# Transformer block with causal and sliding-window attention: causal score matmuls in 32-column quarters of the array, heads side by side

## The edit

- In causal layers the first pass takes blocks of 32 queries, and the four heads of a group run as four matmuls in the four 32-column quarters of the array, so that the partitions hold 4 heads x 32 queries. Each block stops at its own diagonal. In the first half two blocks share one unit, in the second half each block is a unit; every unit holds two banks. A mask covers 32 columns (64 for the shorter block of two).
- In causal layers the second pass splits the 128 keys of each matmul into four matmuls of 32 keys, one in each quarter.
- The maxima then lie per head and block, so their rows go to the stacked queries in four DMAs of one head each in causal layers, instead of one.
- In sliding layers the first-pass mask covers the outer two thirds of the 96 keys of a block.
- The scheduler's cost figures are adapted, it has a fourth set of weights for the last layer, all weights are new, and one more condition each stands in front of the second pass (in the scheduler) and of the splitting of the maxima (a wait on VectorE).

```diff
-    dict(turn=-0.43, ahead0=-0.31, ahead1=0.83, lead0=1.56, lead1=1.46, late=0.46, Q=-0.18, q=0.52, S=-3.7,
...
+    dict(turn=3.58, ahead0=1.9, ahead1=1.47, lead0=-8.08, lead1=0.4, late=3.49, Q=0.74, q=0.59, S=-1.46, E=0.77,
...
-            self.a_units = [[u for i in range(4 * hf, 4 * hf + 4) for u in self.units(i, self.a_width(i))]
+            self.a_units = [[(i, b, 2 - hf) for i in range(4 * hf, 4 * hf + 4) for b in range(0, 4, 2 - hf)]
                             for hf in range(2)]
...
-        return P * (i + 1) if self.causal else REACH
+        i, b, n = unit
+        return P * i + 32 * (b + n) if self.causal else REACH
...
-        return e[0] == "V" or e[0] == "A" and not self.causal
+        return e[0] in "AV" or e[0] == "B" and self.causal
...
-                "N": [("DVE", 0.38, 0.15)], "T": [("PE", 0.12, 0.2), ("DVE", 0.28, 0.05), ("SP", 0.6, 2.3)],
+                "N": [("DVE", 0.38, 0.15)], "T": [("PE", 0.12, 0.2), ("DVE", 0.28, 0.05), ("SP", 2.4 if self.causal else 0.6, 2.3)],
...
-        if kind == "A" and not self.causal:
+        if kind == "A":
             return 2
...
-            return [[(("T", sg), 2), (("E", sg % 4 // 2), 0)], older, []][step]
+            begun = [(("V", self.key_tiles[m][0], self.keys[self.key_tiles[m][0] // 4][0]), 0)] if m >= 0 else []
+            return [[(("T", sg), 2), (("E", sg % 4 // 2), 0)] + begun, older, []][step]
...
+                        if n:
+                            dve.wait_ge(peak_lo, n)
                         dve.tensor_copy(peak_h[:], peak[:, sg % 2, 0, :]).then_inc(peak_cut, 1)
...
+                if plan.causal:
+                    for m in range(n):
+                        block = P * i + 32 * (b + m)
+                        psum = flat_of(a, e) if n == 1 else pair_of(a, e)[:, m, :]
+                        for c in range(0, w, 512):
+                            d = min(512, w - c)
+                            for h in range(HG):
+                                head = HG * (g % 2) + h
+                                pe.matmul(psum[32 * h:32 * h + 32, c:c + d],
+                                          queries[0:SP_ROWS, head, block - HALF * hf:block - HALF * hf + 32],
+                                          keys[0:SP_ROWS, head, W + c:W + c + d],
+                                          start=True, stop=False, skip_group_check=True)
+                        masked = 64 if n == 2 and m == 0 else 32
+                        for h in range(HG):
+                            last = pe.matmul(psum[32 * h:32 * h + 32, w - masked:w], ident_b[:, 32 * h:32 * h + 32],
+                                             mask_a[0][:, 32 * h:32 * h + masked], start=False, stop=True,
+                                             skip_group_check=True)
...
                         for b in range(4):
...
+                            dst = pair_of(a, e)[32 * b:32 * b + 32, t, 0:HG * w]
+                            dst = dst.rearrange("p (h s c) -> p h s c", h=HG, s=3)[:, :, 0:3:2, :]
+                            ends = mask_a[1][:, 32 * b:32 * b + w].rearrange("p (s c) -> p s c", s=3)[:, 0:3:2, :]
+                            last = pe.matmul(dst, ident_b[:, 32 * b:32 * b + 32],
+                                             ends[:, None, :, :].to_broadcast([P, HG, 2, 32]), start=False, stop=True,
+                                             skip_group_check=True)
...
+                    these = queries[:, head, q0 - HALF * hf:q1 - HALF * hf]
+                    if plan.causal:
+                        for b in range(4):
+                            last = pe.matmul(psum[32 * b:32 * b + 32, per * n:per * n + w],
+                                             keys[:, head, first_key + 32 * b:first_key + 32 * b + 32], these,
+                                             start=(per * n % 512 == 0), stop=True, skip_group_check=True)
...
-                        sp.dma_start(q_st[physical(a, g // 2)][hf][SP_ROWS:MAX_ROWS, HG * (g % 2):HG * (g % 2) + HG, :],
-                                     peak_b[:, sg % 2, :]).then_inc(peak_rows[sg % 2], 16)
+                        heads = q_st[physical(a, g // 2)][hf][SP_ROWS:MAX_ROWS, HG * (g % 2):HG * (g % 2) + HG, :]
+                        if plan.causal:
+                            for h in range(HG):
+                                sp.dma_start(heads[:, h, :].rearrange("r (b q) -> r b q", q=32),
+                                             peak_b[:, sg % 2, 32 * h:32 * h + 32]).then_inc(peak_rows[sg % 2], 16)
+                        else:
+                            sp.dma_start(heads, peak_b[:, sg % 2, :]).then_inc(peak_rows[sg % 2], 16)
```

More of the change, by code:

```diff
@@ L67 @@
[L67 to L76, removed]
+    dict(turn=3.58, ahead0=1.9, ahead1=1.47, lead0=-8.08, lead1=0.4, late=3.49, Q=0.74, q=0.59, S=-1.46, E=0.77,
+         P=-1.28, A0=3.34, A1=0.86, N0=1.99, N1=2.01, T0=3.2, T1=2.76, B0=-0.91, B1=-0.66, V0=-0.91, V1=-0.83,
+         C0=-1.39, C1=-0.68, R0=-2.79, R1=-0.47, M0=2.55, M1=-2.31, H0=-2.39, H1=2.84, K0=-1.26, K1=0.52, O=-1.95,
+         Y=-2.47, W=-0.84, Z=1.1, L=0.89, G=-2.07, I=-3.28, J=-0.55, D=-1.77, Ua=0, Uc=0, Ub=0, Ud=0, Ue=0, Uf=0,
+         Ug=0, F=0.75, x=-5.28, g=0.87, i=-0.66, j=3.03, w=-0.92, k=0.6, X=-0.16),
@@ new lines @@
+    dict(turn=-0.88, ahead0=1.03, ahead1=2.04, lead0=1.42, lead1=2.1, late=-1.43, Q=-1.55, q=-3.13, S=-3.12,
+         E=4.12, P=-1.44, A0=-1.19, A1=-2.54, N0=-3.23, N1=-2.23, T0=-0.91, T1=1.8, B0=-2.76, B1=-2.5, V0=0.27,
+         V1=-2.46, C0=-1.32, C1=0.45, R0=-2.1, R1=-1.29, M0=-3.52, M1=-2.47, H0=3.95, H1=-2.46, K0=-1.02, K1=1.62,
+         O=-1.7, Y=-4.48, W=-3.29, Z=2.68, L=-1.14, G=-3.96, I=0.33, J=-1.88, D=-1.55, Ua=0, Uc=0, Ub=0, Ud=0,
+         Ue=0, Uf=0, Ug=0, F=0.64, x=-0.35, g=-1.38, i=-1.25, j=-2.03, w=1.15, k=4.37, X=-1.18),
@@ new lines @@
+    dict(turn=2.91, ahead0=1.7, ahead1=1.6, lead0=2.5, lead1=0.15, late=-0.47, Q=0.94, q=0.84, S=0.99, E=1.23,
+         P=2.3, A0=2.84, A1=0.99, N0=1.51, N1=3.34, T0=2.4, T1=2.14, B0=-0.61, B1=-0.53, V0=-0.62, V1=-0.67,
+         C0=-1.01, C1=-0.82, R0=0.09, R1=-2.65, M0=0.27, M1=5.04, H0=-1.38, H1=-2.97, K0=-3.89, K1=0.42, O=-2.11,
+         Y=-0.42, W=-0.58, Z=-0.05, L=0.95, G=-3.19, I=3.03, J=-2.52, D=-2.21, Ua=0.13, Uc=-1.29, Ub=-1.08,
+         Ud=-0.79, Ue=-6.26, Uf=0.16, Ug=3.26, F=3.05, x=-2.45, g=6.64, i=-1.72, j=-1.81, w=-1.49, k=0.24, X=3.4),
@@ new lines @@
+    dict(turn=-0.8, ahead0=4.44, ahead1=1.26, lead0=1.8, lead1=2.24, late=0.14, Q=-1.42, q=-1.46, S=-2.51, E=3.11,
+         P=-1.55, A0=-0.89, A1=-2.13, N0=-2.91, N1=-1.99, T0=-1.37, T1=4.67, B0=-2.49, B1=-2.06, V0=-1.69,
+         V1=-1.37, C0=2.82, C1=-1.04, R0=-1, R1=-1.43, M0=-2.93, M1=-1.9, H0=0.35, H1=-1.95, K0=-0.7, K1=-2.91,
+         O=-2.46, Y=-2.95, W=-2.94, Z=1.22, L=-0.78, G=-2.83, I=-1.41, J=-1.46, D=-1.57, Ua=0, Uc=0, Ub=0, Ud=0,
+         Ue=0, Uf=0, Ug=0, F=1.07, x=1.58, g=-0.78, i=-2.71, j=6.12, w=0.17, k=0.43, X=-1.14))
@@ L103, in __init__ @@
         if self.causal:
-            self.a_units = [[u for i in range(4 * hf, 4 * hf + 4) for u in self.units(i, self.a_width(i))]
+            self.a_units = [[(i, b, 2 - hf) for i in range(4 * hf, 4 * hf + 4) for b in range(0, 4, 2 - hf)]
                             for hf in range(2)]
         else:
-            self.a_units = [[(i, 0, HG, REACH) for i in (4 * hf, 4 * hf + 2)] for hf in range(2)]
+            self.a_units = [[(i, 0, 8) for i in (4 * hf, 4 * hf + 2)] for hf in range(2)]
         self.b_units = [[u for j in self.keys[hf] for u in self.units(j, self.b_width(hf, j))]
@@ L119, in __init__ @@
         self.tail = range(12 if self.final else 6)
-        self.us, self.program, self.banks, self.fill = self.order(LIKES[2 if self.opening else 0 if self.causal else 1])
+        self.us, self.program, self.banks, self.fill = self.order(LIKES[2 if self.opening else 3 if self.final else 0 if self.causal else 1])
     def units(self, tile, width):
@@ L125, in units, with a_width @@
         return [(tile, h, per, 1024 // per) for h in range(0, HG, per)]
-    def a_width(self, i):
-        return P * (i + 1) if self.causal else REACH
+    def a_width(self, unit):
+        i, b, n = unit
+        return P * i + 32 * (b + n) if self.causal else REACH
     def queries(self, hf, j):
@@ L211, in steps @@
         if kind == "A":
[L212 to L216, removed]
+            unit = self.a_units[e[1] // 4][e[2]]
+            n, w = unit[2], self.a_width(unit)
+            masks = 32 * (2 * n - 1)
+            us = 0.01 + 0.00043 * (n * w + masks) if self.causal else 0.75
+            return [("PE", us, 0.2), ("DVE", 0.16 + 0.00104 * n * w, 0.05)]
         if kind == "B":
             j, _, heads, _ = self.b_units[e[1] // 4][e[2]]
-            w = heads * self.b_width(e[1] // 4, j)
-            return ([("PE", 0.00043 * w * (1 if self.causal else 2), 0.2), ("ACT", 0.26 + 0.00073 * w, 0.07)]
+            width = self.b_width(e[1] // 4, j)
+            w = heads * width
```

(86 more changed lines are left out.)

8 lines of the change are left out of this document (1 added, 7 removed).

## What the kernel has to compute

```python
x = x + attn_a(layernorm(x), W1, b1, Wp, bp)      # causal, 16 heads of 16
x = x + ffn(layernorm(x), w_gate, w_up, w_down)   # 256 -> 768 -> 256, silu(gate) * up
x = x + attn_b(layernorm(x), Wq, Wk, Wv, Wo, last_k_init, last_v_init)
x = x + ffn(layernorm(x), w_gate, w_up, w_down)

# attn_a
w = jnp.einsum('bhqd,bhkd->bhqk', q, k) / dk
mask = jnp.tril(jnp.ones((S, S), dtype=x.dtype))
w = jax.nn.softmax(w * mask - (1.0 - mask) * NEG_BIG, axis=-1)
a = jnp.einsum('bhqk,bhkd->bhqd', w, v)
# attn_b: window W = 64
scores = jnp.einsum('blhd,blwhd->blwh', q, k_win) * dh ** (-0.5)
attn = jax.nn.softmax(scores, axis=2)
out = jnp.einsum('blwh,blwhd->blhd', attn, v_win).reshape(b, l, d)
```

## Baseline

| what | value |
|---|---|
| time, median of 3 runs | 1326.31 us (1325.27 to 1327.34) |
| the profiled execution's own time, its span | 1328.82 us, 1327.1 us |
| TensorE matmul busy | 1233.5 us (93%), 11648 matmuls |
| VectorE, ScalarE, GpSimd busy | 860.1 us (65%), 775.9 us (58%), 417.8 us (31%) |
| row maxima of the first pass (L1028, VectorE) | 405.6 us busy, x416 |
| second-pass scores (L1470) and causal first-pass scores (L1448), TensorE | 242.4 us and 179.0 us busy |
| chain that ended last, by engine | PE 64%, ACT 10%, DVE 10%, issue 5%, SPq 5%, POOL 3%, DMA 2% |

### Its profile

How to read it: one execution, slowest core, us unless ns; L and a number is a source line. 1 busy time by engine, 2 the same in 40 slices (tenths; PEclk the granted TensorE clock), 3 DMA queues, 4 the chain that set the end, 5 groups by cost and what they waited for, 6 DMA issues and landing times.

```text
span 1327.1 us, 29244 instructions
## 1 busy us (share of the span) xinstructions
PE 1233.5 (93%) x11648; PEld 789.5 (59%) x11648; DVE 860.1 (65%) x1544; ACT 775.9 (58%) x1125; POOL 417.8 (31%) x406
## 2 busy tenths in 40 slices
PE   5999989998999999989999999999999999999988
PEld 5433458776853337866784333886687433488666
DVE  5888726556589845555659883555557988356562
ACT  4546765565654674657465567555655566755662
POOL 6612533213341213311344122441235212342132
PEclk9999999999999999999999999999999999999999
DMA  7600402634350031344343030143435203016330
GB/s 243 190 27 26 161 18 84 171 104 159 86 141 26 23 116 65 99 136 133 118 130 106 2 120 19 64 140 104 138 104 166 70 11 119 27 62 178 94 105 33
DMA packets 108967, 130.00 MB, mean 98 GB/s; under 512 B 29632, under 2 KB 89088, under 8 KB 107904
## 3 DMA queue, kind: packets, MB, share of 16 engines
q1 hardware_dynamic: 108832, 128.11, 31.9%
HBM read 46.21 MB, written 11.61 MB: 44 GB/s over the span
## 4 chain that ended last, share of the span: by engine, by line
PE 64%; ACT 10%; DVE 10%; issue 5%; SPq 5%; POOL 3%; DMA 2%; POOLq 0%; ACTq 0%; DVEq 0%
PE ring L1498 10%; PE ring L1470 9%; PE ring L1448 7%; PE ring L1538 6%; PE ring L1539 6%; DVE peak L1028 6%; ACT probs_causal L1224 6%; SPq L1743 4%; PE ring L1553 4%; PE ring L1558 3%; PE ring L1395 3%; PE ring L1361 2%; PE ring L1362 2%; PE ring L1363 2%; PE ring L1294 2%
## 5 line engine op out<-in xcount | busy, mean ns | idle before, releaser
L1028 DVE TENSOR_REDUCE peak<-ring 128x1 f32<-128x768 f32 (+8 forms) x416 | 405.6, 1012 | 83.9 <-PE ring L1395 64.5
L1224 ACT ACTIVATE probs_causal<-ring 128x1024 f32<-128x1024 f32 (+1 forms) x320 | 289.5, 938 | 174.7 <-PE ring L1470 153.2
L1470 PE MATMUL ring<-q_st,k_st 98*128 98x512 bf16 (+6 forms) x1408 | 242.4, 283 | 12.7 <-DMA q_st<-peak_b 3.4
L1448 PE MATMUL ring<-k_st,q_st 96*128 96x512 bf16 (+3 forms) x768 | 179.0, 328 | 14.8 <-DVE peak L1028 6.0
L1470 PEld LDWEIGHTS ring<-q_st,k_st 98*128 98x128 bf16 (+1 forms) x1408 | 101.8, 98 | 145.5 <-DVE peak L1028 41.0
L918 POOL TENSOR_SCALAR_AFFINE_SELECT probs_causal<-probs_causal 128x512 f32<-128x512 f32 x128 | 82.7, 648 | 306.5 <-ACT probs_causal L1224 306.3
L924 POOL TENSOR_TENSOR onf<-onf,o_hi 128x512 fp32r<-128x512 f32 x64 | 82.7, 1294 | 304.4 <-ACT o_hi L1244 304.4
L930 POOL TENSOR_TENSOR h_lo<-hid,h_hi 128x512 fp32r<-128x512 f32 x96 | 122.2, 1286 | 157.0 <-ACT h_hi L1277 156.4
L1498 PE MATMUL ring<-probs_causal,V 128*32 128x512 f32 (+3 forms) x1536 | 163.5, 501 | 4.0 <-POOL probs_causal L918 3.2
L1538 PE MATMUL ring<-xt_hi,w_gu_sb 128*128 128x512 f32 x384 | 152.1, 396 | 5.9 <-DVE xt_lo L962 5.2
L1539 PE MATMUL ring<-xt_lo,w_gu_sb 128*128 128x512 f32 x384 | 150.1, 391 | 0.0
(11 more groups left out here) (130 smaller groups left out, 2105.4 us busy)
## 6 DMA issues: line engine op xcount, KB each, us to landing
q_st<-q_part SPq DMA_DIRECT2D x192, 128.0 KB, 2.4
w_gu_sb<-img_gu SPq DMA_DIRECT2D x56, 384.0 KB, 4.5
k_st<-k_part SPq DMA_DIRECT2D x96, 144.0 KB, 2.6
k_st<-k_part SPq DMA_DIRECT2D x96, 128.0 KB, 2.4
w_qkv<-img_qkv SPq DMA_DIRECT2D x7, 1536.0 KB, 6.6
on_hi<-o_hi SPq DMA_DIRECT2D x64, 128.0 KB, 2.7
on_lo<-onf SPq DMA_DIRECT2D x64, 128.0 KB, 2.9
y<-X SPq DMA_DIRECT2D x8, 512.0 KB, 2.9
```

The costliest lines, as they stand in the source:

```text
L1028: dve.tensor_reduce(dst, scores, AX.X, ALU.max).then_inc(a_max, 1)
L1224: act.activation(block[0:rows, n % slots, h:h + heads, 0:w], heads_of(flat_of(a, e), unit, w)[0:rows], ACT.Exp).then_inc(exp_done, 1)
L1448: pe.matmul(psum[:, per * n + c:per * n + c + d], q, keys[0:SP_ROWS, head, W + c:W + c + d], start=(per * n % 512 == 0), stop=False, skip_ ...
L1470: last = pe.matmul(psum[0:rows, per * n:per * n + w], keys[:, head, first_key:first_key + rows], queries[:, head, q0 - HALF * hf:q1 - HALF ...
```

## Timing with the edit

Run time went down by 2.2%.

| | before | after |
|---|---|---|
| time, median (lowest to highest) | 1325.79 us (1324.45 to 1327.34) | 1297.37 us (1291.93 to 1298.0) |
| ratio of after to before, 95% interval | | 0.9778 (0.976 to 0.9797) |
| profiled execution's own time, its span | 1328.82 us, 1327.1 us | 1291.93 us, 1290.2 us |
| TensorE matmul busy, matmuls | 1233.5 us, 11648 | 1179.9 us, 17763 |
| VectorE busy | 860.1 us | 851.0 us |

The kernel became 2.2% faster, about 28 us.

What follows compares the result with a forecast made beforehand. TensorE was taken to lead causal attention, VectorE close behind: TensorE about -55 us, VectorE -16 us, not all arriving. Counting 7 us per causal layer (four) and 1.5 us per sliding one gave -34 us: 1292 us, range 1264 to 1319.

Steps and rivals of the forecast that it cites:

- the new scheduler weights: Whole kernel: part of the slower case, where new orders that fit badly end at 1335 us; slower had chance 0.07.
- TensorE loses 55 us and leads.: Causal attention: TensorE, busy 105.55 of 110 us, leads and VectorE's maxima follow; the change takes about 55 us from TensorE.
- Changes of array shape are 20 us.: Causal value matmuls: some 50 changes of array shape per layer, 0.1 us each, counted as 20 us of TensorE, an estimate.
- Masks give 19 us.: Causal masks on TensorE: columns fall from 65536 to 20480, which saves 19 us of at least 74.1 us busy time.
- Score columns give 9 us: Causal scores on TensorE: heads side by side trim the triangle by 20480 columns, 9 us.
- sliding masks give 7 us: Sliding layers on TensorE: masks lose 256 of 768 columns in 64 units, 7 us.
- VectorE limits, so 7 us per causal layer arrive.: Causal attention: VectorE, 16 us lighter, would fill 90 of 110 us, so only 7 us per causal layer arrive.
- Four DMA issues for the maxima and two banks for each unit could make it slower.: Causal layers: two-bank first-pass units and four queue issues per group's maxima delay the second pass; 1335 us, slower 0.07.

## Afterwards

### Why the prediction of the time was right, and its account only half right

The forecast was 1292 us, from 34 us of gain; the change measured 1297.37 us against 1325.79, a gain of 28 us (ratio 0.9778, 0.976 to 0.9797). Direction and size held. The account behind them had one step missing and several terms of the wrong size, and these errors offset each other: the work that was to give the 34 us gives about half of the measured gain, and the order, which the sum put at nothing, the other half. That the number came so close is in part luck.

**The main cause, as measured.** In causal attention TensorE is busy 137.03 of 143.75 us in one layer. VectorE is busy 109.09 us, can only wait for 14.5 us at the layer's end, and waits 15.0 us for TensorE's first pass. About half of the gain is work taken away, half the new order together with the new units. With all causal work taken away but the old order kept, the kernel was 1.1% faster (1313.38 us, ratio 0.986 to 0.9922); with the new units and order kept but every column of the scores, masks and maxima put back, it was 1.25% faster (1308.72 us, ratio 0.9841 to 0.9908). Both have the quarters, which in the old order gave 0.16% (interval up to none). The two sum to 2.3%, and the change gives 2.2%. The intervals leave each share open by a quarter or so.

**The missing step: the order.** The prediction treated the new scheduler weights as a risk and gave them nothing in the sum. They, with the new units, shortened VectorE's wait for the first pass in one causal layer from 15.0 to 5.6 us; with every column back it is 6.5 us. With the same columns gone in the old order it is 12.9 us. Over all causal layers the wait was 52.5 to 74.8 us in the kernels with the old order and 27.2 to 33.1 us in those with the new one, whatever work was put back or taken away. So order and units set this wait, and work changes it less. In the sliding layers the same wait grew, from 17.2 us before to 32.0 us after. How much is the order and how much the cut into units of 32-query blocks with two banks each stays open: no run has one without the other.

**"TensorE loses 55 us and leads."** Its loss in busy time was 53.6 us, but 23.5 us of that are filler matmuls, which only fill idle time. And it does not lead alone: putting back 18 us of its work into the changed kernel cost 4 to 6 us. What the sum left out is the clock: TensorE's mean granted share fell from 0.994 to 0.988, which by estimate took back up to 8 us.

**"Changes of array shape are 20 us."** The prediction counted 50 changes of 0.1 us in a causal layer. They fell from 96 to 9 there, and one between mask and value matmuls costs 0.09 us (the value matmuls start 0.15 us after the mask, in quarters 0.06 us). With the quarters alone TensorE's busy time in one causal layer fell by 4.4 us, by estimate 18 us in four, so the total was guessed well from a count too low. TensorEngine Tiling (Array Packing) of the Trainium skill, section Key Properties, says that changing the tiling mode drains TensorE; the 0.09 us agree with it. But removing nearly all of them from the old order gained 2 us, with no certainty that it is more than none.

**"Masks give 19 us."** Put back, the causal mask columns cost about 6 us. The distance over one set of four masks fell from 0.06 to 0.03 us and not to the quarter that the column count gives. TensorE: Matmul & The Clock Gate of the Trainium skill, section "Wait — 56ns, not 53.3ns?", puts a floor of about 25 ns under the distance from one matmul's start to the next, however small they are. Between the four quarters of a set that doesn't hold here: they start 3 to 4 ns apart, and the four take 0.03 us together. From one set to the next it agrees: in one causal layer no complete set was followed by scores sooner than 0.025 us, where 32 columns are 0.013 us.

**"Score columns give 9 us", "sliding masks give 7 us".** Put back one after the other, the score columns cost nothing beyond the masks' 6 us, and the sliding masks, put back alone, 2 us, neither resolved. In sliding layers the eight masks and the change of shape behind them did shorten, from 0.43 to 0.33 us; the kernel's time hardly followed.

**"VectorE limits, so 7 us per causal layer arrive."** Between the two profiled executions, 37 us apart, the attention stretch of the second, third and fourth causal layer became 11.5 to 11.9 us shorter, of which a part only moved, as projection matmuls: the feed-forward stretches ahead of these three grew by 1.3 to 3.5 us. What remains is 8.4 to 10.2 us. In the first causal layer the feed-forward block starts ahead of the last value matmuls before the change and behind them after it; attention and feed-forward block together became 5.0 us shorter there (201.9 to 196.9 us). That is 34 us of the 37, so 7 us a layer fits the 28 us of the medians, and the four sliding attention stretches gave 3 us together where 6 were forecast. The reason given was half of it. VectorE's reductions fell by 20 us, where 16 were forecast, and its busy time as a whole by 9 us. But taken away alone, in the old order, these 20 us gave 0.26%: half of the saved time came back as waiting for TensorE (64.5 to 74.8 us). In the changed kernel VectorE has little slack left: 26 us more of it, in 32 long pieces near the end of each group, cost 29 us, of which up to 12 us can be TensorE's lower clock in that kernel (0.979). The same 20 us spread as a few columns on every reduction, together with TensorE's 18 us and the sliding masks, cost 11 us. So a piece seems to cost by where it stands, not only by its length; no run moved one piece to show it.

**"Four DMA issues for the maxima and two banks for each unit could make it slower."** Nothing of it shows: in the second causal layer's attention TensorE has no wait for the transfer of the maxima, before or after.

### What to carry to other kernels

When two engines feed each other through a few buffers and both are busy most of the time (95% and 76% here), a part of the work taken from one of them can give almost nothing (0.16% and 0.26%). More of it, taken from both, gave 1.1%, and a better order of the same work as much again. Whether both engines have to be relieved for that, no run shows. Look for the wait of the second engine for the first, here 15 us in one causal layer, and ask what the order does to it. Before a part of the gain is put down to removed work, put the work back under the new order and take it away under the old one; the two runs together tell the shares. And look at the granted clock of both kernels before a few us are explained by anything else.

### What the runs showed of the hardware

- First-pass score matmuls of 512 columns in four quarters ran at the rate of whole-array ones: 0.41 us for eight, 1024 array columns. In the old order, the split alone (17600 matmuls instead of 11648) lowered TensorE's busy time from 1233.5 to 1216.9 us.
- The busy time of the 128-column causal masks (74.1 us) was the same with 32-column ones in four quarters (74.8 us), at a quarter of the array columns; start-to-start distances (0.06 to 0.03 us) told the change, busy time didn't.
- One extra reduction of about 0.8 us of VectorE (26 us in 32 pieces), put before the last units of a group, cost 0.9 us of kernel time each, up to 0.4 us of it by the clock.
- The mean granted clock of TensorE moved with the kernel: 0.994 before, 0.988 after the change, 0.979 with those extra reductions, where TensorE's work was the same and its busy time 13.4 us longer. Within that last kernel the times go from 1322.2 us at 0.983 to 1334.03 us at 0.974. What makes the clock fall isn't shown.
